# A graph-and-experts layer: the last chunk of six row groups multiplied in rounded parts, beta added by one addition

## The diff under test

All eight chunks of groups 1 to 6 become split chunks. For those and for group 0, ScalarE makes four 128 x 128 identities, each scaled with the beta of its tile, ahead of the group, and VectorE adds them to the four diagonal blocks in one addition over a strided view. VectorE makes this addition ahead of the low part of chunk 6 (before: behind it), and ScalarE rounds chunk 7 behind the addition. The smaller groups keep their additions. The store of identities has two halves, used by turns.

```diff
-               for k in (FIRST_SPLITS if g == 0 else range(7) if g < FULL else range(3) if g == FULL else ()))
+               for k in (FIRST_SPLITS if g == 0 else range(8) if g < FULL else range(3) if g == FULL else ()))
...
+def diags_added(g):
+    return min(g + 1, FULL) + sum(TILES_OF[FULL:g + 1])
...
+        beta_diag = sb("beta_diag", [P, 2, GT, P])
...
@@ ScalarE
                 if m >= PARTS:
                     act.wait_ge(chunk_used, chunk_of_split(m - PARTS) + 1)
+                if k == chunks_of(g) - 1:
+                    act.wait_ge(diag_added, diags_added(g))
                 nc.scalar.copy(high[:, m % PARTS], adj_sb[:, slot_of(g, k)]).then_inc(hi_ready, 1)
+
+            def make_diag(g):
+                if g >= 2:
+                    act.wait_ge(diag_added, diags_added(g - 2))
+                for t in range(GT):
+                    n = FIRST_TILE[g] + t
+                    last = nc.scalar.activation(beta_diag[:, g % 2, t, :], ident[:], ACT.Identity, scale=beta_sb[:, n:n + 1])
+                last.then_inc(diag_made, 1)
...
+            act.wait_ge(consts, 1)
+            act.wait_ge(params_in, 16 * 5)
+            make_diag(0)
             for k in FIRST_SPLITS:
                 round_chunk(0, k)
             for k in range(PARTS):
                 round_chunk(1, k)
+            make_diag(1)
             for g in range(1, FULL + 1):
                 copy_agg(g - 1)
                 round_chunk(g, 3)
...
                 round_chunk(g, 6)
+                round_chunk(g, 7)
                 for k in range(PARTS):
                     if g < FULL:
                         round_chunk(g + 1, k)
+                if g + 1 < FULL:
+                    make_diag(g + 1)
@@ VectorE
             def add_diag(g):
                 k = chunks_of(g) - 1
                 dve.wait_ge(adj_in[slot_of(g, k)], landed(g, k))
+                if g < FULL:
+                    dve.wait_ge(diag_made, g + 1)
+                    flat = adj_sb[:, slot_of(g, k), 0:P]
+                    blocks = bass.AP(flat.tensor, flat.offset, [flat.ap[0], (GN + P, GT), (1, P)])
+                    v.tensor_tensor(blocks, blocks, beta_diag[:, g % 2], ALU.add).then_inc(diag_added, 1)
+                    return
...
                 low_part(g, 5)
+                add_diag(g)
                 low_part(g, 6)
-                add_diag(g)
                 choose(g - 1)
+                low_part(g, 7)
                 if g < FULL:
                     low_part(g + 1, 0)
                 place(g - 1)
@@ TensorE
             def split_chunk(g, k, step):
                 m = split_no(g, k)
                 pe.wait_ge(hi_ready, m + 1)
+                if k == chunks_of(g) - 1:
+                    pe.wait_ge(diag_added, diags_added(g))
...
                 for u in range(count):
-                    last = mm(agg, z_hi[:, first + u, :], low_part[:, u, :], start=False, stop=False)
+                    last = mm(agg, z_hi[:, first + u, :], low_part[:, u, :], start=False,
+                              stop=(k + 1 == chunks_of(g) and u + 1 == count))
```

More of the change, by code:

```diff
@@ L327, in program @@
         chunk_used = sem("chunk_used")
+        diag_made = sem("diag_made")
         diag_added = sem("diag_added")
@@ L1067, in whole_chunk @@
                 if k == chunks_of(g) - 1:
-                    pe.wait_ge(diag_added, FIRST_TILE[g] + TILES_OF[g])
+                    pe.wait_ge(diag_added, diags_added(g))
                 count = tiles_in_chunk(g)
```

## The computation

```python
def _L0_gnn_ref(x, adj, kernel, bias, beta):       # x is the layer-normed input
    scale = jnp.reciprocal(jnp.sum(adj, axis=1) + beta)
    agg = adj @ x + beta[:, None] * x
    return scale[:, None] * agg @ kernel + bias

x = x + _L0_gnn_ref(_layernorm(x, axis=-1), adj, ...)
x = x + ffn(_layernorm(x))      # router over 64 experts, top 2 of them per row, gated sum
```

## Where the time went without the edit

| | us |
|---|---|
| median of 3 runs | 393.07 |
| lowest and highest run | 391.39, 393.65 |
| span of the profiled execution | 391.1 |
| TensorE busy in it | 344.0 |
| VectorE busy in it | 301.0 |
| ScalarE busy in it | 165.7 |
| GpSimd busy in it | 217.8 |

### One profiled run, no edit

One profiled execution on the slowest core, in us unless ns is written; L12 is line 12 of the kernel. 1 busy time (PEld: TensorE's weight loads), 2 busy tenths in 40 slices (PEclk: granted clock), 3 DMA queues, 4 the chain that ended last, 5 costly groups with the idle time before them and its releaser, 6 DMA issues.

```text
span 391.1 us, 8569 instructions
## 1 busy us (share of the span) xinstructions
PE 344.0 (88%) x2076; PEld 284.8 (73%) x2076; DVE 301.0 (77%) x924; ACT 165.7 (42%) x267; POOL 217.8 (56%) x219
## 2 busy tenths in 40 slices
PE   6999799997999999999998995999999999999300
PEld 2436587884786877868868984899999999998300
DVE  3779679969989899899895755887777767676167
ACT  2576485565673864765733212211222212222173
POOL 4460003028886857848666573647777777777500
PEclk9899899999999999999999998899999999999855
DMA  8999999899996996969969056589999999996197
GB/s 315 359 427 381 341 420 393 307 428 365 379 408 222 419 392 243 418 267 383 403 246 370 23 149 200 167 239 302 298 304 299 306 275 309 290 280 202 34 379 259
DMA packets 45561, 119.28 MB, mean 305 GB/s; under 512 B 7641, under 2 KB 19566, under 8 KB 37346
## 3 DMA queue, kind: packets, MB, share of 16 engines
q1 hardware_dynamic: 29090, 97.21, 67.0%
q10 hardware_dynamic: 11520, 13.26, 11.4%
q0 software_dynamic: 4928, 8.54, 6.0%
HBM read 104.02 MB, written 16.65 MB: 309 GB/s over the span
## 4 chain that ended last, share of the span: by engine, by line
PE 37%; DVE 32%; DMA 13%; ACT 9%; issue 5%; SPq 2%; POOL 1%; POOLq 0%; DVEq 0%; ACTq 0%
DVE adj_low L778 15%; PE bank L1195 9%; DMA adj_ring<-adj_t 8%; PE bank_pair L1209 5%; ACT adj_high L649 4%; PE bank L1209 4%; PE bank L1074 4%; DMA x_sb<-x 3%; PE bank L1189 2%; PE bank L1092 2%; ACT payload L664 2%; PE bank_pair L1206 2%; PE bank L1206 2%; DVE x_sb L1012 2%; PE bank L1088 2%
## 5 line engine op out<-in xcount | busy, mean ns | idle before, releaser
L778 DVE TENSOR_TENSOR adj_low<-adj_ring,adj_high 128x2048 fp32r<-128x2048 f32 x47 | 106.9, 2286 | 17.8 <-ACT adj_high L649 17.7
L585 POOL DMA_INDIRECT dispatched_rows<-payload,slot x64 | 90.3, 1411 | 48.0 <-DMA dispatched_rows<-pad_rows 17.7
L649 ACT CAST adj_high<-adj_ring 128x2048 fp32r<-128x2048 f32 x47 | 89.5, 1906 | 53.8 <-DMA adj_ring<-adj_t 31.7
L593 POOL DMA_INDIRECT expert_answers<-adj_ring,ans x90 | 88.5, 983 | 33.0 <-issue 20.0
L1088 PE MATMUL bank<-adj_high,z_hi 128*128 128x512 f32 (+1 forms) x200 | 80.0, 404 | 1.1 <-ACT adj_high L649 1.1
L1089 PE MATMUL bank<-adj_high,z_lo 128*128 128x512 f32 (+1 forms) x200 | 75.2, 380 | 0.0
L1074 PE MATMUL bank<-adj_ring,z_sb 128*128 128x128 f32 (+2 forms) x240 | 64.8, 421 | 2.5 <-DVE z_sb L764 2.5
L974 DVE TENSOR_SCALAR adj_ring<-bank,adj_ring 128x128 f32<-128x128 f32 x184 | 55.9, 345 | 9.8 <-PE bank L1195 7.3
L1195 PE MATMUL bank<-xt_sb,adj_ring 128*128 128x128 f32 x368 | 57.6, 280 | 0.1
L1074 PEld LDWEIGHTS bank<-adj_ring,z_sb 128*128 128x128 f32 x240 | 36.4, 194 | 23.9 <-issue 21.8
L1092 PE MATMUL bank<-adj_low,z_hi 128*128 128x512 f32 (+1 forms) x200 | 51.5, 382 | 0.2 <-DVE adj_low L778 0.2
(11 more groups left out here) (155 smaller groups left out, 422.0 us busy)
## 6 DMA issues: line engine op xcount, KB each, us to landing
adj_ring<-adj_t SPq DMA_DIRECT2D x64, 1024.0 KB, 9.0
adj_ring<-w_pack SPq DMA_DIRECT2D x52, 257.5 KB
adj_ring<-w_pack ACTq DMA_DIRECT2D x40, 257.5 KB
dispatched_rows<-pad_rows SPq DMA_DIRECT2D x8, 528.0 KB, 10.0
adj_ring<-expert_answers SPq DMA_DIRECT2D x8, 512.0 KB, 6.8
adj_ring<-dispatched_rows SPq DMA_DIRECT2D x52, 66.0 KB
adj_ring<-dispatched_rows ACTq DMA_DIRECT2D x40, 66.0 KB
out<-x_sb SPq DMA_DIRECT2D x8, 256.0 KB, 4.2
```

The lines of the kernel that those rows point to most:

```text
L585: pool.indirect_dma_start(rows, bass.IndirectOffsetOnAxis(ap=slot[:, b, t, k:k + 1], axis=0), payload[:, b, t, k, :], None).then_inc(scatt ...
L593: pool.indirect_dma_start(y_tok, bass.IndirectOffsetOnAxis(ap=ans[:, s:s + 1], axis=0), y_sb[:, s, :], None, bounds_check=N * K - 1, oob_i ...
L649: nc.scalar.copy(high[:, m % PARTS], adj_sb[:, slot_of(g, k)]).then_inc(hi_ready, 1)
L778: v.tensor_tensor(low[:, m % PARTS], adj_sb[:, slot_of(g, k)], high[:, m % PARTS].bitcast(F32), ALU.subtract).then_inc(lo_ready, 1)
```

## On the chip

Change in run time: +5.6%.

The changed kernel takes 415.62 us (median of 4 runs, 412.84 to 416.50) against 393.16 us before: 1.0565 times as long, 95% interval 1.0527 to 1.0603. It is 22.5 us slower, where 9 us were forecast.

What follows compares the result with a forecast made beforehand. The prediction took VectorE to be as much a limit as TensorE, in a ring with ScalarE. Five turns gave 9 us, the small-group turn 1, early identities 1, less some 2 absorbed: plus 9, 402 us, 80% range 396 to 407.

Steps and rivals of the forecast that it cites:

- What the change takes from TensorE, and adds to VectorE: Last chunk of six groups, now split: TensorE gains some 0.7 us a group, VectorE pays about 1.3 to 1.9 us.
- ScalarE's order: Between groups, ScalarE's rounding (1.9 us) and identities (1.1) precede the sums' copy (0.6); less 0.9, TensorE stalls about 2.7 us.
- That wait and VectorE's work overlap: At each turn, TensorE's new stall, 2.0 us net, overlaps VectorE's extra work and isn't added to it.
- the sum of plus 9 us: Whole kernel: five turns at 1.8 us give 9, turn into small groups 1, early identities 1, some 2 absorbed.
- its own stall: At each turn between groups: TensorE's new stall of about 2.7 us, less the 0.7 us gained, 2.0 us.
- the wait was priced at its own length: At the turns between groups, TensorE's stall for the copy was counted as about 2.7 us, with no further term.
- The early groups absorbed something: The early groups wait for transfers and absorb some 2 us of the added time.

## Afterwards

### Why the prediction was wrong

**The main cause.** In five of six turns between row groups TensorE now stands for 2.9 to 3.2 us until ScalarE has copied the sums, and then runs at half its clock for about 6 us. The half clock alone costs 12.1 us: with products that nobody reads in the place of the wait, and all else as changed, the kernel took 403.56 us in place of 415.62. The other 10 us are in the main a lengthening of the later full groups from 25.9 to about 27.8 us, which has two causes of equal length side by side: VectorE's eighth subtraction, and the late copy itself.

**What the change takes from TensorE, and adds to VectorE: right.** A split chunk was to take TensorE some 0.7 us less than a whole one, and VectorE was to have 1.3 to 1.9 us more to do in a group. With ScalarE's copy of the sums put ahead of its other work, so that TensorE no longer stood, a group took 27.78 us, 1.9 us more than before, and VectorE was busy 1.9 us more in it. With the subtraction for the last chunk cut to a sixteenth as well a group took 25.53 us, and the kernel 392.77 us, level with the kernel before. In that last kernel TensorE took 3.77 us from the start of the last chunk's products to those with the weights (145.15 to 148.92 us), before 4.45 us (145.55 to 150.00 us): 0.7 us less, as forecast.

**ScalarE's order: right.** The forecast said that the rounding (1.9 us), the identities (1.1 us) and the copy (0.6 us), less the 0.9 us that TensorE still has to do, would make it wait 2.7 us. It waited 2.88 us in the middle turns; the scaled identities took 1.17 us from the first to the copy's start.

**That wait and VectorE's work overlap: right.** The forecast counted the longer of the two and not their sum. With the wait filled the kernel took 403.56 us; with VectorE's subtraction cut on top of it 401.66 us. With the copy first and the subtraction kept it took 406.34 us. Only both away bring the loss back. So at full clock the sum of plus 9 us holds: these kernels are 9 to 13 us slower than the kernel before. The sum took 1.8 us a turn, though its own stall came to 2.0 us, and gave no reason; a group at full clock was 1.9 us longer.

**The step that failed: the wait was priced at its own length.** The forecast had no term for the clock, and so took TensorE's products at 2.4 GHz after the wait as before it. The products with the weights took 2.06 us in place of 1.13, the granted clock was 0.50 for about 6 us, and a group 30.6 us in place of 27.8. Five turns at 2.9 us are 14 us by the rows of this one execution; by the medians, the fall of the clock costs 12.1 us. That a pause between bursts of products can bring the clock down and make each burst start slow is what the Trainium skill tells under "TensorE: Matmul & The Clock Gate", section "HAM oscillation — how this bites in real kernels". This case's trace agrees: 2.88 us of idle time, and then the clock at 0.50, turn by turn. Not every pause did so, as the lengths of wait below show.

The trace of the kernel before held a sign of it. At its first turn between row groups TensorE stood for 2.27 us, and the granted clock behind it was 0.69 over 5.45 us (windows view of the kernel before):

```profile
42.55:48.00 5.45, 5.45 (x21) 4.52 (x22) 4.16 (x14) 0.81 (x1) 0.00 (x0) 0.69 0.96 329
```

At its later turns TensorE stood for at most 0.97 us, and the clock stayed up. The clock of 1.00 in the middle groups went with that order of work.

**How near the edge it was.** With the four scaled identities made behind the copy the wait was 1.72 us in four turns, and the products behind it ran at full speed; that kernel took 405.05 us. So 1.2 us of ScalarE's work, in four turns, cost 10.6 us. With a late copy put into the kernel before, and nothing split more, the wait was 2.67 to 2.68 us at four turns and the time 410.30 us; the clock fell behind two of these waits (groups of 30.0 us) and not behind the two others (groups of 28.4 us). So the length of a wait alone doesn't tell whether the clock falls.

**The early groups absorbed something, as forecast.** Of the changed kernel's lengthening, 1.0 us fell to the first of the six groups and 1.5 us to the second, 3.5 to 5.1 us to each later one. With the wait filled by products that nobody reads the first was 0.7 us longer and the second 0.6 us shorter than before.

**What stays open.** With the copy put first four executions took 402.45, 405.73, 406.95 and 409.83 us, and their mean granted clocks were 0.952, 0.944, 0.941 and 0.934: the longer, the lower. Even in the fastest of them the clock was at 0.64 in one stretch of 4 us (137 to 141 us), behind two short waits of TensorE, 0.56 and 1.27 us. The longer ones have no trace, so whether more such dips make them longer isn't shown.

### What to carry to other kernels

When a change puts work of another engine ahead of something that TensorE waits for, look up how long TensorE will stand, and price two cases: the wait at full clock, which may hide under another engine's time, and the same wait with the products behind it at half speed. Look in the trace of before for a wait of like length, and at the granted clock behind it: here the first turn had one. Where several engines are each near the length of a stage, a change that adds to two of them isn't undone by mending one: here the copy put first and the subtraction cut had each to be done, and together they brought back all of the loss. A TensorE gain of 0.7 us a group was worth nothing where VectorE had to pay 1.9 us for it.

### What the runs showed of the hardware

- TensorE's clock fell to half behind idle times of 2.88 to 3.18 us, in five of six turns of the changed kernel, and stayed up behind 1.72 us in four of four turns of the kernel with later identities. The length of the wait alone doesn't decide it. With a late copy in the kernel before, the clock fell behind two of four waits of 2.67 to 2.68 us. In the kernel with later identities it stayed at 1.00 behind 3.48 us (first turn) and fell behind 2.00 us (fifth of the turns after that one), where the eight products took 1.70 us.
- Products whose result nobody reads kept the clock at 1.00: twelve of 512 columns, 2.76 us, in the place of the wait, made the kernel 12.1 us faster without any other change.
